# Softmax sums inverted by turned 32x32 blocks, and a new order of the work of a batch, in a fused cross-attention and mixture-of-experts kernel

## What was changed

After it the sum rows are brought to columns by a transpose of each 32x32 block (sumT), one column of each block is inverted (7 columns for 224 sums of each head's rows, instead of 224), the inverses are repeated 32 times by a second transpose (srec), and the product reads obk in PSUM and writes attn. The product is now the last reader of obk, so the first values of the next batch wait for it (norm_step) instead of for the shuffle (o_done, which is gone). The normalisation has three steps (o.0, o.1, o.2) instead of four, all near the start of a part. ORDER is rewritten: among other moves the first units follow the turn of the last values (vt.2), score chunks st.0 and st.1 stand together, st.10 stands between the last two units, and kv.2.1 stands after pv.4.

```diff
--- before.py
+++ after.py
@@ -66,9 +66,9 @@
 
 
 ORDER = [(w.split(".")[0], *map(int, w.split(".")[1:])) for w in """
-    last u.0 o.0 vt.2 st.0 u.1 st.1 u.2 kv.0.0 u.3 st.2 u.4 x3 st.3 pv.0 o.1 u.5 u.6 kv.0.1 u.7 q3 st.4 st.5 u.8 o.2
-    pv.1 u.9 u.10 pv.2 st.6 u.11 vt.0 u.12 st.7 qb u.13 kv.1.0 u.14 u.15 kv.1.1 o.3 u.16 st.8 u.17 pv.3 u.18
-    vt.1 u.19 st.9 u.20 st.10 u.21 kv.2.0 u.22 u.23 kv.2.1 st.11 pv.4 mx qm
+    last vt.2 o.0 u.0 u.1 st.0 st.1 u.2 kv.0.0 o.1 o.2 st.2 u.3 u.4 x3 st.3 pv.0 u.5 st.4 u.6 kv.0.1 u.7 q3 u.8
+    pv.1 u.9 vt.0 u.10 st.5 u.11 st.6 u.12 kv.1.0 u.13 st.7 u.14 pv.2 u.15 u.16 kv.1.1 st.8 qb u.17 u.18 pv.3
+    u.19 vt.1 st.9 u.20 u.21 kv.2.0 u.22 st.10 u.23 st.11 pv.4 kv.2.1 mx qm
     """.split()]
 NPROB, NPV = 4, NC // 2
 
@@ -85,7 +85,6 @@
 
 
 VSTEPS = [1, 2, 4]
-UP = list(range(16, 32)) * 2
 CREDIT = 2
 
 
@@ -157,7 +156,8 @@
         qf = [sb(f"qf{p}", [128, BLK], F32, att) for p in range(2)]
         qres = sb("qres", [128, BLK], F32, att)
 
-        ssum, srec = (qf[p][:, 0:224] for p in range(2))
+        sumT, srec = (qf[p][:, 0:224] for p in range(2))
+        recT = qf[0][:, 224:231]
 
         attn_flat = attn[:, :, :].rearrange("p j t -> p (j t)")
         xnat = attn_flat[:, 0:NT * D].rearrange("p (n d) -> p n d", d=D)
@@ -257,7 +257,6 @@
         st_ready = sem("st_ready")
         exp_done = sem("exp_done")
         pv_ready = sem("pv_ready")
-        o_done = sem("o_done")
         norm_step = sem("norm_step")
         y_ready = sem("y_ready")
         res_done = sem("res_done")
@@ -512,8 +511,9 @@
 
             def values(b, p, r):
 
-                if r == 0:
-                    pe.wait_ge(o_done, b + 1)
+                if r == 0 and (not isinstance(b, int) or b):
+
+                    pe.wait_ge(norm_step, 4 * b)
                 if 2 * r % 4 == 0:
                     pe.wait_ge(v_done, 4 * b + VSTEPS[2 * r // 4])
                 for c in (2 * r, 2 * r + 1):
@@ -1107,8 +1107,7 @@
             norm_x(3)
             cut_q(2)
 
-            nc.vector.memset(nparts[:, :, :], 0.0).then_inc(o_done, 1)
-            dve.wait_ge(o_done, 1)
+            dve.wait_ge(vec, own(nc.vector.memset(nparts[:, :, :], 0.0)))
 
             def minus_max(b):
 
@@ -1135,19 +1134,20 @@
             def finish(b, n):
 
                 if n == 0:
+
                     dve.wait_ge(pv_ready, b + 1)
-                    nc.vector.tensor_copy(attn[:, :, bass.ds(b * NQ, NQ)],
-                                          obk[:, 0:224].rearrange("p (j q) -> p j q", j=J)).then_inc(norm_step, 1)
-                    nc.vector.stream_shuffle(ssum, obk[:, 0:224], UP).then_inc(o_done, 1)
-                elif n < 3:
-                    if n == 1:
-                        dve.wait_ge(o_done, b + 2)
-                    c = slice((n - 1) * 112, n * 112)
-                    nc.vector.reciprocal(srec[:, c], ssum[:, c]).then_inc(norm_step, 1)
+                    nc.vector.transpose(sumT, obk[:, 0:224]).then_inc(norm_step, 1)
+                    dve.wait_ge(norm_step, 4 * b + 1)
+                    nc.vector.reciprocal(recT, sumT.rearrange("p (k r) -> p k r", r=32)[:, :, DH]).then_inc(norm_step, 1)
+                elif n == 1:
+
+                    dve.wait_ge(norm_step, 4 * b + 2)
+                    nc.vector.transpose(srec, recT.unsqueeze(2).to_broadcast([128, 7, 32])).then_inc(norm_step, 1)
                 else:
-                    o = attn[:, :, bass.ds(b * NQ, NQ)]
                     dve.wait_ge(norm_step, 4 * b + 3)
-                    nc.vector.tensor_tensor(o, o, srec.rearrange("p (j q) -> p j q", j=J), ALU.mult) \
+                    nc.vector.tensor_tensor(attn[:, :, bass.ds(b * NQ, NQ)],
+                                            obk[:, 0:224].rearrange("p (j q) -> p j q", j=J),
+                                            srec.rearrange("p (j q) -> p j q", j=J), ALU.mult) \
                         .then_inc(norm_step, 1)
 
             def part(b, i, p, now=False, nxt=False, turn=False, kv=False, end=False):
```

## What the kernel has to compute

```python
Q = (query @ Wq).reshape(b, q_len, G, Hpg, dh)          # 32, 56, 4, 4, 16
K = (key @ Wk).reshape(b, kv_len, G, dh)                # 32, 1500, 4, 16
V = (value @ Wv).reshape(b, kv_len, G, dh)
scores = jnp.einsum('bqghd,bkgd->bghqk', Q / math.sqrt(dh), K)
scores = scores + m * rel[None, None, None]
scores = jnp.where(mask[:, None, None, None, :], scores, neg)
w = jax.nn.softmax(scores, axis=-1)
out = jnp.einsum('bghqk,bkgd->bqghd', w, V).reshape(b, q_len, G * Hpg * dh)
x = x + out @ Wo
x = x + ffn(layernorm(x))                               # 32 experts, top 6, and a shared one
```

## Where the time went without the edit

| what | value |
|---|---|
| time, median of 3 | 1270.9 us (1269.66 to 1272.49) |
| the profiled execution | 1269.51 us, span 1267.7 us |
| busy: PE, PEld, DVE, ACT, POOL | 1194.4, 822.7, 883.8, 595.2, 604.4 us |
| chain by engine | PE 82%, DVE 8%, DMA 3%, issue 2% |

### One profiled run, no edit

One profiled execution on the slowest core, in us unless ns is written; L12 is line 12 of the kernel. 1 busy time (PEld: TensorE's weight loads), 2 busy tenths in 40 slices (PEclk: granted clock), 3 DMA queues, 4 the chain that ended last, 5 costly groups with the idle time before them and its releaser, 6 DMA issues.

```text
span 1267.7 us, 25655 instructions
## 1 busy us (share of the span) xinstructions
PE 1194.4 (94%) x8516; PEld 822.7 (65%) x8516; DVE 883.8 (70%) x1737; ACT 595.2 (47%) x981; POOL 604.4 (48%) x542
## 2 busy tenths in 40 slices
PE   5783999999999999999999999797999999999998
PEld 3341555555555655555555555456899999899997
DVE  7761888888888888888888888547554545554454
ACT  4241666666666666666666666524222222222221
POOL 3251464554544645545455455003555555556553
PEclk9795999999999999999999999996999999999999
DMA  7887545545445445454455554902231313121310
GB/s 208 235 220 171 162 128 133 166 127 157 136 128 163 131 130 165 128 159 133 131 160 133 137 156 128 376 18 49 64 70 44 87 45 88 48 67 45 87 44 30
DMA packets 96510, 158.22 MB, mean 125 GB/s; under 512 B 11482, under 2 KB 80458, under 8 KB 95930
## 3 DMA queue, kind: packets, MB, share of 16 engines
q1 hardware_dynamic: 96370, 157.54, 45.3%
q10 hardware_dynamic: 96, 0.10, 0.0%
HBM read 131.50 MB, written 26.10 MB: 124 GB/s over the span
## 4 chain that ended last, share of the span: by engine, by line
PE 82%; DVE 8%; DMA 3%; issue 2%; ACT 1%; POOL 1%; SPq 1%; DVEq 0%; POOLq 0%; ACTq 0%
PE stp L746 20%; PE sbk L544 13%; PE obk L523 11%; PE misc L558 11%; PE stp L509 10%; PE sbk L732 5%; PE misc L567 3%; PE obk L732 2%; PE misc L732 2%; DVE maxp L1159 2%; PE stp L652 2%; DMA k_parts<-kparts 2%; PE sbk L576 1%; DMA q_parts<-qparts 1%; PE stp L616 1%
## 5 line engine op out<-in xcount | busy, mean ns | idle before, releaser
L1159 DVE TENSOR_REDUCE maxp<-sbk 112x1 f32<-112x512 f32 (+1 forms) x768 | 491.2, 672 | 126.2 <-PE sbk L544 125.2
L796 ACT ACTIVATE probs<-stp 128x896 f32<-128x896 f32 (+1 forms) x384 | 337.8, 916 | 75.1 <-PE stp L509 72.7
L948 POOL TENSOR_TENSOR kres<-kvf,kparts 64x512 f32<-64x512 f32 (+1 forms) x96 | 108.5, 1130 | 388.8 <-ACT kvf L787 388.8
L544 PE MATMUL sbk<-kst,qs 109*112 109x512 bf16 (+1 forms) x768 | 280.0, 388 | 14.2 <-DVE maxp L1159 5.8
L746 PE MATMUL stp<-x2parts,wgup 128*128 128x448 f32 x1224 | 269.9, 369 | 0.7 <-issue 0.7
L746 PEld LDWEIGHTS stp<-x2parts,wgup 128*128 128x128 f32 x1224 | 230.6, 189 | 23.7 <-issue 2.3
L523 PE MATMUL obk<-probs,vaug 128*32 128x224 f32 (+1 forms) x3072 | 188.8, 360 | 21.8 <-ACT probs L796 21.7
L509 PE MATMUL stp<-qb,kst 109*128 109x224 bf16 (+1 forms) x1536 | 205.9, 260 | 2.1 <-ACT probs L796 2.1
L558 PE MATMUL misc<-kvin,wkv 128*128 128x512 f32 (+1 forms) x384 | 198.6, 600 | 9.9 <-DMA wkv<-w_kv 8.4
L509 PEld LDWEIGHTS stp<-qb,kst 109*128 109x128 bf16 (+1 forms) x1536 | 147.6, 100 | 71.9 <-issue 38.7
L544 PEld LDWEIGHTS sbk<-kst,qs 109*112 109x112 bf16 x768 | 94.5, 129 | 153.1 <-DVE maxp L1159 114.8
(11 more groups left out here) (111 smaller groups left out, 1073.9 us busy)
## 6 DMA issues: line engine op xcount, KB each, us to landing
kvin<-ctx_tr SPq DMA_DIRECT2D x32, 1500.0 KB, 6.3
kst<-k_parts SPq DMA_DIRECT2D x64, 192.0 KB
owned<-shares SPq DMA_DIRECT2D x32, 336.0 KB, 5.3
k_parts<-kparts SPq DMA_DIRECT2D x64, 128.0 KB, 2.9
kst<-k_parts SPq DMA_DIRECT2D x64, 128.0 KB
owned<-shares SPq DMA_DIRECT2D x32, 224.0 KB, 4.5
kst<-k_parts SPq DMA_DIRECT2D x32, 178.5 KB
qst<-q_parts SPq DMA_DIRECT2D x8, 672.0 KB, 9.8
```

The costliest lines, as they stand in the source:

```text
L544: pe.matmul(sbk[u % 2][0:TQ, 0:ks], qs[n][:, q * TQ:q * TQ + TQ], kst[n][:, q // 2, k0:k0 + ks], start=True, stop=True).then_inc(s_ready, 1)
L796: nc.scalar.activation(probs[c % NPROB][0:ks, :].rearrange("k (a n) -> k a n", a=2), stp[c % 2][0:ks, :, 0:448], ACT.Exp).then_inc(exp_don ...
L948: nc.gpsimd.tensor_tensor(kres[:, 0:ts], kvf[n][0:64, 0:ts], kparts[n][:, 0, 0:ts], ALU.subtract).then_inc(k_cut, 1)
L1159: nc.vector.tensor_reduce(maxp[:, q, t:t + 1], sbk[w[1] % 2][0:TQ, 0:THIRD[t][1]], AX_X, ALU.max).then_inc(max_done, 1)
```

## Timing with the edit

Faster: a run takes 0.84% less time than it did.

The changed kernel takes 1260.1 us (median of 5, 1258.74 to 1262.71) against 1270.9 us before; the ratio is 0.9916, 95% interval 0.9901 to 0.9932. So it is faster by 0.8%, 10.8 us, inside the range and just under half of the forecast 22 us. The profiled execution has a span of 1258.2 us against 1267.7.

The account below looks back on a forecast made before the run. The prediction took TensorE to set the 23.0 us batch period. Unblocking (0.2 us) and the moved end (0.6), less 0.1 for the held bank, made 0.7 us x 31 batches = 22 us, hence 1249 us, range 1232 to 1268.

Parts of the forecast that it names:

- 0.7 us for each of 31 batches: Attention loop: lighter normalisation and new order together save 0.7 us a batch, after 0.1 lost; 22 us in all.
- The sign: Whole kernel: the change makes it faster, chance 0.82; same 0.08, slower 0.10.
- TensorE does set the period: Attention batches: TensorE sets the 23.0 us period, its matmuls being 91% of the chain of waits of two batches.
- About 1.0 us is lost at a batch's end, and 0.6 of it comes back: Batch's end: 2.3 us hold about 1.3 us of TensorE work, so about 1.0 is lost; the new order regains 0.6.
- One maximum less behind the last unit, 0.6 us: Batch's end: a chunk of scores between the last two units leaves one maximum instead of two behind, 0.6 us less.
- 2.0 us of each batch belong to other engines: Chain of two batches: issue, maxima and the small steps behind them are 8.6%, or 2.0 us of each batch.
- The lighter normalisation, 0.2 us a batch in what it unblocks: Vector engine in the loop: 1.6 us a batch less work, worth only what it unblocks, perhaps 0.2 us a batch.
- The held sums' bank, 0.1 us lost: Normalisation in each batch: the sums' bank is now held until the product, a loss of 0.1 us.
- the danger that the values wait half a microsecond for it: Start of each batch: first values wait half a microsecond for the sums' bank; part of the slower case, 1280 us, chance 0.10.
- the keys' transfers: Attention loop: fixed-length key transfers come too late for a shorter batch; part of the slower case, 1280 us, chance 0.10.
- The part behind the attention doesn't move: Behind the attention's last batch: the time there stays unchanged.

## Afterwards

### Why the time fell by 10.8 us and not by 22

The main cause of the gain is the new order of a batch, and not its end. (A unit below is one matmul of scores and the maximum taken of it, 24 a batch; the period is the time from one batch to the next; a piece's time is counted from its start to the next piece's.) With the new order and the normalisation of before, its steps placed where the vector engine has room, a batch took 22.74 us and the kernel 1263.8 us, where the kernel before took 1269.4 us beside it. The whole change takes 22.75 us a batch and the kernel before 23.00; over 28 batches that is about 7 us of the 9.5 between the spans. With the new normalisation alone a batch took 23.00 us, as before, and the kernel 1267.7 us against 1270.4: that part of the gain lies behind the loop.

The forecast was 0.7 us for each of 31 batches. The sign was right, and TensorE does set the period. The time fell into the stated range, but not by the terms of the sum: most of the 0.25 us of a batch come from places that the prediction doesn't name. The size failed, in these steps.

**About 1.0 us is lost at a batch's end, and 0.6 of it comes back.** This is the step that failed. The prediction gave the 2.3 us behind the last unit a chunk of scores and a pair of values, 1.3 us. The order list has a third piece there, the second half of a projection. The timeline of the kernel before has all three, between the maxima and the turn at 509.23:

```profile
506.91 0.96 PE L558 MATMUL misc<-kvin,wkv 128*128 128x476 f32 x2
...
507.71 0.55 PE L509 MATMUL stp<-qb,kst 109*92 109x224 bf16 x4
...
508.19 0.96 PE L523 MATMUL obk<-probs,vaug 128*32 128x224 f32 x16
```

0.80 + 0.38 + 0.89 is 2.07 us of work in 2.32 us. With the maxima taken over every second key the same three pieces took 2.08 us. So the vector engine held TensorE at the batch's end for 0.24 us, where the prediction had 1.0.

**One maximum less behind the last unit, 0.6 us.** The changed kernel has this end:

```profile
502.22 2.44 DVE L1159 TENSOR_REDUCE maxp<-sbk 112x1 f32<-112x476 f32 x4 [0.37 <-PE sbk L544]
...
504.28 0.96 PE L523 MATMUL obk<-probs,vaug 128*32 128x224 f32 x16
...
505.18 1.06 PE L558 MATMUL misc<-kvin,wkv 128*128 128x476 f32 x2
...
505.54 0.17 DVE L1125 TENSOR_TENSOR nparts<-sbk,nparts 112x8 bf16<-112x8 f32 x1
...
506.17 0.41 PE L576 MATMUL sbk<-identb,nparts 112*3 112x112 bf16 x5
```

Four maxima run without a gap, so the two last ones still queue; but the steps are done at 505.71 and the turn starts at 506.17: the wait for the vector engine is gone. It bought nothing. TensorE's own work filled most of those microseconds before too, and the half projection that now stands ahead of the turn takes 1.00 us, where it took 0.80 ahead of a chunk of scores: that gives 0.20 back with no engine waited for. With only this end put back the changed kernel took 1260.1 us with a period of 22.72; with only this end moved in the kernel before, the time rose to 1282.5 us (23.37), since the chunk of scores taken from between two earlier units left the second to wait 0.33 us for its bank.

**2.0 us of each batch belong to other engines.** The chain runs through one engine at a time. While it ran through the vector engine, TensorE was working beside it on pieces that the chain doesn't name. Taking the maxima over every second key, about 6 us less for the vector engine in each batch (16 x 0.26 + 8 x 0.25), lowered the period only from 23.00 to 22.61. TensorE's pieces at their cheapest make 21.55 us, and about 0.66 of the rest comes with the values, so less than 0.8 us of the 23.00 can have been waits (1.45 - 0.66), and the maxima account for 0.39 of it. A gain of 0.7 us a batch needed nearly all of them gone.

**The lighter normalisation, 0.2 us a batch in what it unblocks.** It is 1.45 us a batch lighter, close to the forecast 1.6, and with the old order that gave 0.00 in the loop. In the new order it spares a choice: with the old normalisation and its second reciprocal behind the ninth unit the kernel took 1275.2 us, because 0.84 us of vector work between two pairs of maxima held a unit's bank for 0.35 us a batch; moved six units later it cost nothing.

**The held sums' bank, 0.1 us lost, and the danger that the values wait half a microsecond for it.** It costs nothing: the piece ahead of the first values takes 0.48 us in both kernels. The product ends at 511.15 and the first values start at 511.61 in the timeline of the changed kernel. Nor did the keys' transfers set a floor: with the maxima over every second key a batch took 22.61 us, and its chain of waits ran through TensorE alone.

**The part behind the attention doesn't move.** It does, by 2.7 us. Behind the last batch nothing covers the normalisation. The vector engine's part of the two chains, before and after:

```profile
821.60 0.33 DVE attn L1139
821.93 0.40 DVE qf L1141
...
822.36 1.57 DVE qf L1146 x2
...
823.96 0.40 DVE attn L1150
```

```profile
814.69 0.43 DVE qf L1139
...
815.14 0.21 DVE qf L1141
...
815.38 0.42 DVE qf L1145
...
815.82 0.40 DVE attn L1148
```

This is 1.22 us, once. The other 1.5 us are in the output projection, where the granted clock was 0.88 on average in the profile of before and 1.00 in that of after (the column behind the five engines), a stretch of 3.4 us at 1.2 instead of 2.4 GHz (14.1 x 0.12 / 0.5):

```profile
824.40:838.50 14.10, 14.01 (x34) 7.08 (x35) 1.96 (x5) 0.00 (x0) 0.00 (x0) 0.88 0.06 26
```

```profile
816.30:829.00 12.70, 12.64 (x35) 6.35 (x36) 2.06 (x5) 0.00 (x0) 0.00 (x0) 1.00 0.29 119
```

TensorE had stood idle for 2.96 us ahead of these matmuls before, and for 1.74 us after. All three kernels with the new normalisation had the short idle time and no dip (12.1 to 12.3 us for these matmuls). Of the five with the old one, four had a dip (13.8, 13.8, 13.5 and, with only the end moved, 15.0 us) and one, the new order with the second reciprocal behind the ninth unit, had none (12.1 us). So the dip goes with the longer idle time but doesn't always come with it. The times agree with a share of it in the change: the new normalisation alone gained 2.7 us by the medians of ten and nineteen executions, with no gain in the loop, and only 1.22 us of that is the shorter chain.

**Where the 0.25 us of a batch come from.** By the pieces, 0.20 stand in the middle and 0.10 at the batch's end with the last values, less 0.03 at the start. In the middle the old order has the units 11 to 15 with a 0.38 us copy of queries between their maxima, and the pieces of the units 14 and 15 took 0.58 us together; halving the maxima removed 0.15 us there, which shows that much as a wait for the vector engine. The new order puts the copy behind a later chunk of scores.

Another 0.07 us in the middle stand at the first half of the second projection, 0.93 us before and 0.86 after, and stayed when the maxima were halved. Its weights wait for the scalar engine's copy of the turned values, which ends at 499.42 in the kernel before:

```profile
499.05 0.37 ACT L772 COPY vaug<-misc 128x256 f32<-128x256 f32 x1
...
499.46 0.30 PEld L558 LDWEIGHTS misc<-kvin,wkv 128*128 128x128 f32 x2
```

In the new order the values are turned two units earlier, and the copy ends 0.85 us ahead of the projection. This is read from the code and the traces; no run moved that turn alone.

At the end, the turn of the maxima and the last values took 1.46 us together, 1.33 when the turn of the values stood next instead of the first unit (with the end of the batch as before), and 1.31 in the changed kernel. The unit waits there for the copy of the maxima out of its bank. In the kernel before:

```profile
486.82 0.63 DVE L1132 COPY qb<-sbk 3x896 bf16<-3x896 bf16 x1 [0.65 <-PE sbk L576]
...
487.69 0.42 PE L544 MATMUL sbk<-kst,qs 109*112 109x512 bf16 x1
```

The copy ends at 487.45, and in eight steady batches of that kernel the unit starts 0.23 or 0.24 us behind it, as it does with the new normalisation alone and with the halved maxima. No run took that wait away alone.

### What to carry to other kernels

Before a gap on the bottleneck engine is priced, list every piece of work that the program's order puts into it, and subtract their start-to-start times; the shares of a chain through another engine aren't idle time of the first. A piece moved into the gap can itself grow by its new neighbour, as the half projection did by 0.20 us. In this loop a lighter side engine paid only at the places where the bottleneck's next buffer hung on it, and the place of one heavy instruction mattered more than the sum: 0.84 us between two pairs of maxima cost 0.35 us a batch, more than the new order gained, and nothing elsewhere; behind the loop, where nothing covers it, each saved instruction counted in full.

### What the runs showed of the hardware

A reciprocal on the vector engine over 128x112 took 0.843 us, over 128x7 0.201 us: about 6.1 ns for each further column ((843 - 201) / 105). A maximum took 0.683 us over 512 columns and 0.650 us over 476 in the kernel before, 0.9 ns for each further column. The Trainium skill (VectorE: DVE Perf Modes, "First, the fixed hardware budget") says that a reciprocal is an iterative divide with a repeat count of 8; the trace agrees that it is several times dearer by the column.

A turn of 32x32 blocks of 128x224 f32 took 0.417 us from PSUM and 0.401 us from an operand that repeats 7 columns 32 times, hardly more than the copy of that width (0.381). The Trainium skill (Vector Engine (DVE) Microarchitecture Reference, "The reshape front-end and per-opcode configuration") says that the transposing mode sustains one element per cycle and lane; the small distance to the copy agrees.

Maxima over every second column took 0.422 us for 256 elements and 0.404 us for 238, 1.0 ns for each further element, about the 0.9 ns of the dense ones: a step of two in PSUM cost next to nothing extra by the element.

A half projection over 476 keys (128x128, f32) took 0.80 us from its start to the next piece's ahead of matmuls of the form 109x128 and 1.00 us ahead of transposes of the form 112x3, and 16 matmuls of the form 128x32 took 0.80 us ahead of those transposes with the maxima halved, 0.89 us ahead of the wider forms.
